# A fused attention and mixture-of-experts block: the front regrouped two batches ahead, with three attention batches in it, and expert rows weighted before their scatter

**Profile.** How to read it: one execution, slowest core, us unless ns; L and a number is a source line. 1 busy time by engine, 2 the same in 40 slices (tenths; PEclk the granted TensorE clock), 3 DMA queues, 4 the chain that set the end, 5 groups by cost and what they waited for, 6 DMA issues and landing times.

```text
span 343.8 us, 6832 instructions
## 1 busy us (share of the span) xinstructions
PE 298.0 (87%) x2193; PEld 273.5 (80%) x2193; DVE 234.3 (68%) x665; ACT 195.4 (57%) x408; POOL 172.9 (50%) x168
## 2 busy tenths in 40 slices
PE   4698798969998979989999998899999999999300
PEld 4666576748897879989999998899999999998300
DVE  4866646896543376658759857976677598793696
ACT  2654698553232255486556577656665566862590
POOL 3218777777775003535544862555465448556200
PEclk9578799999999989999999999999999999999955
DMA  7901111125791303656764774576496648601884
GB/s 224 389 1 33 55 56 57 49 84 146 214 344 49 95 2 113 219 174 203 241 215 139 245 241 162 169 259 222 129 299 220 219 149 277 210 31 50 291 308 134
DMA packets 36339, 57.71 MB, mean 168 GB/s; under 512 B 5264, under 2 KB 20240, under 8 KB 36080
## 3 DMA queue, kind: packets, MB, share of 16 engines
q1 hardware_dynamic: 31504, 47.31, 43.4%
q0 software_dynamic: 4800, 9.97, 8.0%
HBM read 45.20 MB, written 15.17 MB: 176 GB/s over the span
## 4 chain that ended last, share of the span: by engine, by line
PE 51%; DVE 9%; ACT 4%; issue 3%; DVEq 0%
PE bank L1069 14%; PE bank L876 8%; PE bank L877 8%; PE bank L878 8%; PE bank L1022 5%; PE bank L1001 4%; DVE x_all L850 2%; PE bank L1048 2%; DVE xT_lo L791 2%; ACT qT_all L480 2%; DVE wide L802 2%; PE bank L996 1%; DVE qT_all L726 1%; ACT xT_hi L498 1%; DVE xT_lo L796 1%
## 5 line engine op out<-in xcount | busy, mean ns | idle before, releaser
L339 POOL DMA_INDIRECT result<-h_sb,wide x86 | 94.4, 1098 | 106.5 <-DVE h_sb L810 91.2
L509 ACT ACTIVATE gate_sb<-bank,down 128x256 f32<-128x256 f32 x129 | 60.5, 472 | 51.6 <-PE bank L878 50.0
L876 PE MATMUL bank<-xT_hi 128*128 128x256 f32 x258 | 84.4, 327 | 6.0 <-DVE xT_lo L796 5.8
L1069 PE MATMUL bank<-down,wide 128*128 128x128 f32 x516 | 78.1, 274 | 0.0
L333 POOL DMA_INDIRECT slot_x<-wide,slot x64 | 62.7, 980 | 25.8 <-issue 18.2
L802 DVE SCALAR_TENSOR_TENSOR wide<-bank,down,gate_sb 128x256 f32<-128x256 f32 x129 | 61.2, 480 | 18.4 <-ACT gate_sb L509 17.0
L878 PE MATMUL bank<-xT_hi,xT_lo 128*128 128x256 f32 x258 | 73.4, 284 | 0.0
L877 PE MATMUL bank<-xT_lo,xT_hi 128*128 128x256 f32 x258 | 73.3, 284 | 0.0
L1069 PEld LDWEIGHTS bank<-down,wide 128*128 128x128 f32 x516 | 68.1, 191 | 0.0
L791 DVE TENSOR_TENSOR xT_lo<-up,xT_hi 128x768 fp32r<-128x768 f32 x43 | 41.1, 955 | 31.4 <-ACT xT_hi L498 31.4
L876 PEld LDWEIGHTS bank<-xT_hi 128*128 128x128 f32 x258 | 49.8, 193 | 7.7 <-DVE xT_lo L796 7.5
(11 more groups left out here) (120 smaller groups left out, 478.7 us busy)
## 6 DMA issues: line engine op xcount, KB each, us to landing
up<-in_expert SPq DMA_DIRECT2D x43, 384.0 KB, 3.2
down<-in_expert SPq DMA_DIRECT2D x43, 259.0 KB, 3.6
wide<-slot_x SPq DMA_DIRECT2D x43, 132.0 KB, 3.1
wide<-result SPq DMA_DIRECT2D x8, 512.0 KB, 7.7
x_all<-in_x SPq DMA_DIRECT2D x4, 512.0 KB, 5.7
out<-x_all SPq DMA_DIRECT2D x8, 256.0 KB, 2.3
slot_x<-in_pads SPq DMA_DIRECT2D x12, 132.0 KB
slot_x<-in_pads SPq DMA_DIRECT2D x1, 1452.0 KB
```

The lines of the kernel that those rows point to most:

```text
L339: nc.gpsimd.indirect_dma_start(result, bass.IndirectOffsetOnAxis(ap=xs_sb[j % ROW_RING][:, s, D:D + 1].bitcast(u32), axis=0), ys_sb[:, j % ...
L509: nc.scalar.activation(egate[:, m % 4, :], bank[UP_BANKS[m % 4]][:, 0:SLOTS], ACT.Gelu, bias=e2_sb[j % WEIGHT_RING][:, CR + c:CR + c + 1]) ...
L876: mm(dst, w_high, x_high, start=True, stop=False)
L1069: last = mm(bank[u][:, s * D:(s + 1) * D], eact[:, u, c, s * P:(s + 1) * P], e2_sb[j % WEIGHT_RING][:, W_DOWN + c * D:W_DOWN + (c + 1) * D ...
```

**Timings so far.**

| what | number |
|---|---|
| time, median of 3 runs | 343.85 us (343.26 to 346.59) |
| the profiled execution's own time | 345.59 us |
| its span | 343.8 us |
| busy: TensorE, VectorE, ScalarE, GpSimd | 298.0, 234.3, 195.4, 172.9 us |
| TensorE's mean granted clock | 0.938 |
| TensorE busy in 30 to 40 us | 7.11 of 10.00 us |
| TensorE busy in 150 to 300 us | 145.8 of 150 us |
| ScalarE, VectorE busy in 200 to 250 us | 32.68, 37.18 of 50 us |
| push of a row tile by GpSimd (line 333) | 64 times, every 1.26 us or so |
| Gelu of an expert tile (line 509) | 472 ns mean, three a tile |
| weight copy and row copy of a tile on ScalarE (lines 498, 502) | 0.84 and 0.38 us |
| TensorE's weight loads waiting for the front's Gelu (lines 876, 399) | 5.7 us in all up to 110 us |
| rows back from HBM (8 transfers of 512 KB) | 7.7 us each to landing, median |

**Computes.**

```python
xn = layernorm(x)                                   # x: 8 x 512 x 128
q, k, v = (gelu(xn @ W1n) @ W2n for n in "qkv")     # 128 x 128 weights
scores = (q @ k.T) / sqrt(128 * 256) * tril         # per batch, 512 x 512
attn = layernorm(scores @ v) * ln_w + ln_b
ys = (a * gelu(g)) @ Ws2        # a, g = split(xn @ Ws1), 256 wide each
top_val, top_idx = top_k((xn @ Wr + br) / 1.5, 2)   # 12 experts
w = softmax(top_val)
yr = sum over the two picked experts e of w_e * geglu(xn @ We1[e]) @ We2[e]   # 384 wide
out = x + attn + ys + yr
```

**Patch.** The routing and normalising groups become five (one, one, two, two and two batches), and transposes, logits and normalisation of batch b + 2 are issued while batch b is multiplied. The routing's scratch moves from the shared part's buffer to the expert weights' buffers, the copy of the rows goes from ScalarE to a transfer, the low parts of batches 0 and 1 go to GpSimd, and the bias adds go from the front into the expert loop. Attention of batches 0, 1 and 2 is done in the front, that of 3, 4 and 5 in the loop. The two weights of a token are made per group by a Tanh and travel with the row through the sorted table; ScalarE multiplies the expert's output rows by them before the scatter. In the tail TensorE sums the two rows of a token for batches 0 to 4 by two products with the identity into one PSUM bank, and VectorE adds the bank; batches 5 to 7 take two plain adds. The warm-up on TensorE grows from 48 products to 80, and 8 more after the first transposes.

```diff
-GROUPS = 4
-GT = TILES // GROUPS
-GB = GT // TPB
+
+GROUPS = ((0, 1), (1, 1), (2, 2), (4, 2), (6, 2))
+LAST = len(GROUPS) - 1
+GT = 2 * TPB
 EG = E * GT
 ITEMS = 3 * BATCH
-WARM = 48
+WARM = 80
+LEAN_AT = {5: 1, 11: 2, 16: 3, 21: 4}
...
-DIAG_AT = {1: 1, 8: 2, 15: 3, 22: 4, 29: 5}
+FRONT = 3
+DIAG_AT = {3: 3, 10: 4, 17: 5}
 LEFT_AT = {j + 1: b for j, b in DIAG_AT.items()}
 REST_AT = {j + 2: b for j, b in DIAG_AT.items()}
 ATTEND_AT = {j + 3: b for j, b in DIAG_AT.items()}
...
-SUMMED = (24, 26) + tuple(30 + 2 * n for n in range(BATCH - 2))
-NORMAL_AT = {17: 0, 18: 1, 19: 2, 38: 3, 39: 4, 40: 5}
...
+MOMENTS_AT = {2: 0, 23: 1}
+SHIFT_AT = {5: 0, 26: 1}
+
+SUMMED = (23, 24, 25, 28, 29, 31, 33, 35)
+
+SUMS = (0, 1, 2, 3, 4)
+NORMAL_AT = {7: 0, 11: 1, 14: 2, 28: 3, 30: 4, 32: 5}
+ADD_AT = {8: 0, 12: 1, 15: 2, 29: 3, 31: 4, 33: 5}
+BIAS_AT = {9: 0, 16: 1, 18: 2, 19: 3, 20: 4, 22: 5, 24: 6, 25: 7}
...
+        lg, pos = (e1_sb[0][:, n * EG:(n + 1) * EG] for n in range(2))
+        picked = e1_sb[0][:, 2 * EG:4 * EG]
...
+            def copy_rows(g):
+
+                sp.wait_ge(a_xn, ready(g))
+                sp.wait_ge(a_xn_act, ready(g))
+                sp.dma_start(wide[1][:, tiles_of(g), 0:D], xn[:, tiles_of(g), :]).then_inc(a_two[g], 16)
...
+            def a_low(b):
+                pool.wait_ge(a_hi, b + 1)
+                at = slice(b * SEQ, (b + 1) * SEQ)
+                nc.gpsimd.tensor_tensor(xT_lo[:, at], xnT[b], xT_hi[:, at].bitcast(fp32), ALU.subtract).then_inc(a_low_pool, 1)
+
+            def push(g, k):
 
                 pool.wait_ge(r_slot, g + 1)
-                pool.wait_ge(a_xn, GB * (g + 1))
-                pool.wait_ge(a_xn_act, GB * (g + 1))
+                pool.wait_ge(a_xn, ready(g))
+                pool.wait_ge(a_xn_act, ready(g))
+                pool.wait_ge(r_weight, TOP * (g + 1))
                 if k:
-                    pool.wait_ge(a_two, GB * (g + 1))
-                for t in range(g * GT + part * TPB, g * GT + (part + 1) * TPB):
...
+            def lean_of(g):
+
+                at = tiles_of(g)
+                act.wait_ge(r_gap, g + 1)
+                nc.scalar.activation(lean[:, at], gap[:, at], ACT.Tanh, scale=0.5 * INV_TAU).then_inc(r_lean, 1)
...
+                    a_normal(2)
+                    lean_of(0)
+                if n < 2:
                     evac(m)
-                if m == 0:
...
+                    a_out(b + 2)
+                if m in LEAN_AT:
+                    lean_of(LEAN_AT[m])
+                if n == 2 and b + 3 < BATCH:
+                    a_normal(b + 3)
+                if m == ITEMS - 7:
                     act.wait_ge(shared_in, 32)
                     nc.scalar.activation(ws1_hi[:, :], ws1_sb[:, :], ACT.Copy).then_inc(ws1_high, 1)
...
                 if b == BATCH - 2:
-                    scores_left(0, 1)
-                if b == BATCH - 1:
-                    scores_rest(0, 0)
-            attention_out(0, 1)
+                    scores_left(0, 7)
+            scores_rest(0, 6)
+            scores_left(1, 5)
+            attention_out(0, 7)
+            scores_rest(1, 4)
+            scores_left(2, 7)
+            attention_out(1, 5)
+            scores_rest(2, 6)
+            attention_out(2, 7)
 
...
+            def weigh_rows(j):
+                act.wait_ge(e_bias, j + 1)
+                for n in range(SUB):
+                    last = nc.scalar.activation(ys_sb[:, j % RESULT_RING, n, :], ys_sb[:, j % RESULT_RING, n, :], ACT.Copy,
+                                                scale=xs_sb[j % ROW_RING][:, n, D + 1:D + 2])
+                last.then_inc(e_yev, 1)
...
                     rows_high(j + 1)
                 expert_gate(j, 1)
+                if j >= 2:
+                    weigh_rows(j - 2)
                 expert_gate(j, 2)
...
                     attention_normal(NORMAL_AT[j])
-                if j == RATIO_AT:
-                    act.wait_ge(r_gap, GROUPS)
-                    nc.scalar.activation(ratio[:, :], gap[:, :], ACT.Exp, scale=INV_TAU).then_inc(r_exp, 1)
-                    nc.scalar.activation(table_in[:, :], bcol[:, 0:1], ACT.Gelu)
...
+            def weights(g):
+
+                at = tiles_of(g)
+                dve.wait_ge(numbered, TOP)
+                dve.wait_ge(r_lean, g + 1)
+                for k in range(TOP):
+                    nc.vector.tensor_scalar(wide[k][:, at, D + 1], lean[:, at], 0.5 if k else -0.5, 0.5, ALU.mult, ALU.add).then_inc(r_weight, 1)
 
...
-                add_bias(b)
-            dve.wait_ge(r_start, 1)
             for b in range(BATCH):
-                for c in range(CS):
-                    shared_product(b, c)
+                shared_product(b, 0)
+                if b == 0:
+                    assign()
+                elif b == 1:
+                    assign_rows()
+                shared_product(b, 1)
                 if b:
                     add_shared(b - 1)
                 if b == BATCH - 2:
-                    scores_diag(0, 0)
+                    scores_diag(0, 6)
+            scores_diag(1, 4)
+            scores_diag(2, 6)
             add_shared(BATCH - 1)
...
-                                        ALU.add).then_inc(e_yev, 1)
+                                        ALU.add).then_inc(e_bias, 1)
 
             weight_low(0)
+            attention_stats(0)
...
-                if j == RATIO_AT + 1:
-                    dve.wait_ge(r_exp, 1)
-                    step(nc.vector.tensor_scalar(denom[:, :], ratio[:, :], 1.0, None, ALU.add))
-                    step(nc.vector.reciprocal(weight[:, 0, :], denom[:, :]))
-                    nc.vector.tensor_tensor(weight[:, 1, :], ratio[:, :], weight[:, 0, :], ALU.mult).then_inc(f_weight, 1)
+                if j in BIAS_AT:
+                    add_bias(BIAS_AT[j])
             expert_rows(EXPERT_TILES - 2)
...
+            def add_sum(b):
+                dve.wait_ge(f_sum, b + 1)
+                dve.wait_ge(x_add, last_add[b])
+                added(b, nc.vector.tensor_tensor(batch(x_all, b), batch(x_all, b), bank[b % 4][:, :].rearrange("p (t d) -> p t d", d=D), ALU.add))
+
+            def add_experts(b):
                 dve.wait_ge(y_in[b], 16)
-                dve.wait_ge(x_add, last_add[b])
-                for t in range(TPB):
-                    n = b * TPB + t
-                    last = nc.vector.scalar_tensor_tensor(x_all[:, n, :], y_in_sb[b][:, 0, t, :], weight[:, 0, n:n + 1], x_all[:, n, :],
-                                                          ALU.mult, ALU.add)
-                added(b, last)
-                dve.wait_ge(f_scaled, scaled)
-                dve.wait_ge(x_add, last_add[b])
-                added(b, nc.vector.tensor_tensor(batch(x_all, b), batch(x_all, b), y_in_sb[b][:, 1, :, :], ALU.add))
+                for k in range(TOP):
+                    dve.wait_ge(x_add, last_add[b])
+                    added(b, nc.vector.tensor_tensor(batch(x_all, b), batch(x_all, b), y_in_sb[b][:, k, :, :], ALU.add))
 
...
-            dve.wait_ge(f_weight, 1)
-            add_experts(0, 1)
+            add_sum(0)
             attention_shift(2)
-            add_experts(1, 2)
+            add_sum(1)
+            add_sum(2)
             add_attention(6)
             add_attention(7)
-            for b in range(2, BATCH):
-                add_experts(b, b + 1)
+            add_sum(3)
+            add_sum(4)
+            for b in range(len(SUMS), BATCH):
+                add_experts(b)
 
         @block.tensor
...
+            def warm():
+                for _ in range(8):
+                    mm(bank[7][:, 0:P], zeros16[:, :], zeros16[:, :], start=True, stop=True)
...
                 b, n = m // 3, m % 3
+                to, at = bank[m % 2][:, :], slice(b * SEQ, (b + 1) * SEQ)
                 if m >= 2:
                     pe.wait_ge(b_gelu, m - 1)
                 if n == 0:
-                    pe.wait_ge(a_lo, b + 1)
-                at = slice(b * SEQ, (b + 1) * SEQ)
-                split_mm(bank[m % 2][:, :], w1_hi[:, n, :], w1_lo[:, n, :], xT_hi[:, at], xT_lo[:, at]).then_inc(b_h, 1)
+                    pe.wait_ge(a_hi, b + 1)
+                mm(to, w1_hi[:, n, :], xT_hi[:, at], start=True, stop=False)
+                mm(to, w1_lo[:, n, :], xT_hi[:, at], start=False, stop=False)
+                if n == 0 and b < 2:
+                    pe.wait_ge(a_low_pool, b + 1)
+                elif n == 0:
+                    pe.wait_ge(a_lo, b - 1)
+                mm(to, w1_hi[:, n, :], xT_lo[:, at], start=False, stop=True).then_inc(b_h, 1)
 
...
+            warm()
+            logits(0)
             transposes(1)
-            logits(0)
-            logits(1)
             pe.wait_ge(w1_low, 1)
             hidden(0)
             hidden(1)
+            logits(1)
             pe.wait_ge(w2_in, 16)
...
                     ranks(0)
-                elif m == 2:
-                    transposes(2)
-                    transposes(3)
-                elif m == 3:
```

(181 more changed lines are left out.)

237 lines of the change are left out of this document (105 added, 132 removed).

**Effect.** Run time went down by 4.4%.

The changed kernel takes 329.38 us (median; 327.84 to 331.33) against 344.7 us before, a ratio of 0.9555 (95% interval 0.948 to 0.9631). The prediction was 327 us in a range of 318 to 338. The profiled execution took 330.08 us, its span is 328.3 us, TensorE's mean granted clock 0.982 where it was 0.938. Ratios here compare the fast executions of two kernels, medians take all executions, and the profile of the kernel before with 112 warm-up products is of a slow one.

The account below looks back on a forecast made before the run. TensorE was taken as nearly full in the expert loop and most of the front, VectorE as bounding the tail. From 343.9 us, less 5 (tail), 2.5 (loop) and 9 (front), came 327 us, range 318 to 338.

Parts of the forecast that it names:

- The front gives 9 of about 14 us, from TensorE's gaps and its low clock: Front: of about 14 us in TensorE's idle gaps and a half-clock stretch, 9 us were expected to be won.
- the clock, to which the prediction gave 5 of the 14 us: Front, 10 to 20 us: TensorE ran at half clock, counted among what could be won.
- The gap that the prediction saw at the end of the front, 2.9 us: End of the front, 110 to 122.6 us: 2.9 us of TensorE idle time, counted among what could be won.
- The two attention batches are neutral: Two attention batches move from loop to front: the same TensorE work, so neutral in themselves.
- The row scatter stays hidden: Row scatter, 64 × 1.26 us: it starts earlier and stays hidden.
- The loop gains 2.5 us from the lost Exp and Gelu reload: Expert loop: two ScalarE table loads of 1.28 us go; about 2.5 us gained with the refill.
- The bias adds go into VectorE's slack: Expert loop: eight bias adds of 0.69 us each fit into VectorE's slack.
- Weighting rows on ScalarE fits between two gates: Expert loop: some 0.77 us more ScalarE work per 4.4 us tile, of which it uses 2.6, fits between two gates.
- The tail gives a net 5 us: Tail: VectorE's adds fall from 14.7 to 7.6 us; after last-tile weighting and TensorE's sums, net 5 us gained.

**Why the prediction was right.**

The main cause of the measured gain is the regrouped front. With it, the Tanh weights and the moved bias adds alone, and tail and attention placement as before, the kernel took 333.07 us (ratio 0.9665), 11.2 of the 15.3 us. The first expert product came at 110.59 us there, against 122.63 and 121.04 in two profiles of the old front. Tanh weights in the kernel before, without anything else, took it from 344.45 to 341.68 us; in the run with the new front most of that went again, as told below. The rest of the gain is the tail.

- *The front gives 9 of about 14 us, from TensorE's gaps and its low clock.* The mechanism was right, and the size nearly: the first expert product came 10.5 to 12.0 us earlier, and the first tile of the loop gave 1.2 to 2.6 us of that back. Its products took 10.55 us, at a granted clock of 0.50 for the first 6 us behind a wait of TensorE for its first rows; they took 9.39 and 7.96 us in the two profiles of the old front. Within the front's gain the gaps count for more than the clock, to which the prediction gave 5 of the 14 us. TensorE's waits up to 80 us fell from 14.5 to 6.2 us, and work of q, k and v starts at 11.5 in place of 16.5 us because the first group is one batch. The gap that the prediction saw at the end of the front, 2.9 us, was not won: the changed kernel has 4.84 us there. Keeping TensorE busy with products of zeros in the old front held the granted clock at 1.00 from 10 to 45 us, where stretches had 0.50 and 0.67. The first shared product came 3.0 to 4.6 us earlier there (72.76 us, against 77.36 and 75.76 in two profiles of the old front), where the change brought 11.7. The kernel still took 343.45 against 344.45 us (ratio 0.9961, interval 0.9912 to 1.001); in the profile 1.5 us were lost again in the loop, where the clock fell to 0.50 behind a wait of 1.92 us. How slow: products of 512 columns start 0.43 us apart at a granted clock of 0.50, the lower of its two levels (1.2 and 2.4 GHz), and 0.23 us apart at 1.00. The Trainium skill, "TensorE: Matmul & The Clock Gate", section "Wait — 56ns, not 53.3ns?", gives 426.7 and 215.7 ns for this; the trace agrees with the first and is a little above the second.

- *The warm-up.* The prediction gave it no term. Going back to 48 products in the changed kernel left 329.74 us against 329.38, and 112 products in the kernel before left 344.34 against 344.28. No part of the gain shows from it.

- *The two attention batches are neutral.* Right: 333.33 us with attention of three batches in the front and 333.07 with one, both with the old tail. But it is a balance of two new waits. With one batch in the front TensorE waits 3.13 us for the first rows of the sorted table; with three, that wait is filled and 4.84 us are lost at the first expert product, where VectorE takes the statistics of three batches (2.41 us) ahead of the low part that TensorE needs. That moving these statistics would return the 2.41 us was not tried.

- *The row scatter stays hidden.* True of the changed kernel, where the last of GpSimd's 64 pushes ends at 105.0 us and TensorE still has attention to do. With one attention batch in the front TensorE was done at 106.1 us, and though the last push had ended at 104.86, it started on the first loaded rows only at 109.25. So the pushes with the landing and loading of their rows are the next limit of the front.

- *The loop gains 2.5 us from the lost Exp and Gelu reload.* Nearly what the loads are worth: with a Tanh in the kernel before, its loop led by 2.2 us from the seventh tile on, and the time fell by 1.0% (interval of the ratio 0.9857 to 0.9934). Against a profile in which the granted clock fell to 0.50 behind the wait for these loads, the lead was 3.7 us. *The bias adds go into VectorE's slack* did not hold where it was measured: with the attention at its old tiles and the bias adds in the loop, that lead shrank by 1.2 us, and TensorE's waits for VectorE in tiles where both the attention and the bias are added to x rose from 1.81 to 3.08 us. In the changed kernel's loop, where the adds stand in other tiles, no such wait of TensorE is longer than 0.54 us and all together are 1.8; what the adds cost there was not measured alone.

- *Weighting rows on ScalarE fits between two gates.* Right: from VectorE's add of the expert bias in the first of the 43 tiles to that in the last it is 170.8 us with the weighting and 170.7 us without.

- *The tail gives a net 5 us.* Right: with the old tail the stretch from the last expert product to the end took 32.2 us, as before, and 27.7 us with the new one; the time moved by 4 us (333.33 against 329.38). VectorE has 7.1 us less to do, but for the first batches it waits for TensorE's sums, 10 products (20 entries of the trace) in 9.03 us or 1.8 us a batch, about the 1.9 that were expected. They ran at a granted clock of 1.00; TensorE had 1.54 us of idle time before them.

**What to carry to other kernels.**

Fill an engine's early waits by making the first unit of work smaller and by issuing the next unit's preparation between the products of this one; look first at the sum of that engine's waits before and after: holding its clock up while the waits stayed moved this kernel by 0.4%. At the entry of a stretch that TensorE fills, a wait can cost more than its length, here 2.6 us of slow products behind a wait of 3.13 us. Work that has to be done anyway and depends on nothing late (here attention batches) can cover the wait for a slower chain, such as the scatter; it gains only if it brings no wait of its own, and here the two came out even (333.33 and 333.07 us). A weight that multiplies a row can travel with it and be applied where an engine has slack, which turns four weighted adds at the end into plain ones.

**What was not expected of the hardware.**

Tanh beside Gelu needed no table load here: 5 calls between Gelus of 0.19 to 0.23 us each, where an Exp and the Gelu after it took a load of 1.28 us each. Holding TensorE's granted clock at 1.00 through a front with stretches at 0.50 moved the whole kernel by 0.4%, with an interval that includes no change. And one and the same wait was followed by the full clock in one profile and by 0.50 in another: 1.92 us behind the table loads, at a price of 1.5 us in the loop.
